# Masks added by VectorE in the instruction that finds the maximum, in the sink attention and in the window attention of a two-half transformer block

## The chip, the cores and the metric

The kernel runs on one core of a Trainium2 chip. The metric is device time in microseconds (us) of one execution of the whole program. The engines are called as the profile does: PE is TensorE, PEld its weight loads, DVE is VectorE, ACT is ScalarE, POOL is GpSimd, SP is SyncE.

## What is computed

The input is x, four sequences of 512 rows of width 128. The program runs a half step of a feed-forward layer (sink attention and a mixture of experts), then a layer with two attentions side by side and an MLP, then the second half step. Two places hold a masked softmax; their reference, cut to that:

```python
# window attention: 16 heads of width 8, blocks of 128 queries, own and previous block of keys
scores = einsum('bhnre,bhnse->bhnrs', qb, kc) / sqrt(E)
band = (s >= r + 1) & (s <= r + W)          # W = 128, the first block has its own keys alone
scores = where(mask, scores, -1e30)
attn = softmax(scores, axis=-1)
out = einsum('bhnrs,bhnse->bhnre', attn, vc)
# beside it, linear attention on features elu(q)+1, elu(k)+1, causal, in chunks of 128
```

The sink attention has 16 query heads of width 64 on 4 key heads, rotary positions, a window of 128 and for each head a learned sink value in the denominator of the softmax. Its mask has one key more (s >= r in the previous block).

## The kernel before

All tensors of a sequence (a "batch" below, four of them) stay in SBUF. Every engine runs an instruction list of its own, written out in Python; the order in a list is the order of the code, and semaphores tie the lists together (`wait_ge` before, `then_inc` after an instruction). No scheduler moves anything.

**Sink attention** (`sink_attention`, called for each half). For each batch a stage of products makes queries, keys and values: PE multiplies ten chunks (`products`), DVE applies the rotation in two instructions a chunk (`rope`, L450 and L452), DVE or POOL adds the two parts (L460, L576), ACT rounds the sum to float16 (L625) and POOL forms the low remainder (L568), which PE needs too, since scores are made of three float16 products. The values are rounded on ACT (L615), and DVE forms their low part (L473). Then comes `pairs`: 32 pairs of heads, 8 in each of the 4 blocks of 128 queries. Block 0 has 128 keys (narrow), the others 256 (wide). For pair n:

- PE, `score` (for two pairs at once): a matmul of the identity with the mask writes the mask into the PSUM bank (L757), then the score products add to it (L762). There are four score banks.
- DVE, `row_max`: one reduction over both heads, negated (L493). In iteration n of DVE's loop it is that of pair n + 1.
- ACT, `exps`: two exponentials, from the score bank with the negated maximum as bias into `probs`, which has two buffers (L639). ACT waits until PE has turned pair n - 2.
- PE, `turn`: transposes of the probabilities into PSUM (L778). ACT rounds them to float16 (L654), DVE forms the low part (`part_probs`, L500), PE multiplies with the values (`mix`, L797), DVE copies the result (`take`, L509).
- Once in a block: the sink's terms (L517 to L519), the scales (L526 to L529) on DVE, `scale_heads` on POOL (L584); in the next blocks PE turns the result (L701) and projects it (16 matmuls, L708), and DVE adds it to the output (L441).

**Window and linear attention** (`window_and_linear`, once) has the same shape with 32 pairs for each batch: PE `score` with one mask matmul for each pair (L1856) and one product for each head (L1858), two score banks; DVE `row_max` (L1503); ACT `exps` (L1729), `probs` with two buffers; PE `turn` (L1871); ACT copies (L1739); PE `mix` (L1888). In three pairs of eight PE also makes the sums of the linear attention (L1901, L1902), which DVE multiplies and reduces (L1513, L1520). PE's loop waits for the exponentials of pair n before it writes the scores of pair n + 2 into the same bank:

```python
for n in range(NP + 2):
    if n < NP:
        pe.wait_ge(probed, b * NP + n + 1)
    if n + 2 < NP:
        score(n + 2)
    if n < NP:
        turn(n)
```

DVE also computes the statistics of the next batch (L1381 to L1409) at pair 29 and its normalised rows at pair 31.

## Time and profile before

| | |
|---|---|
| median of 3 runs | 1709.0 us (1708.79 to 1709.67) |
| profiled execution, its own time | 1711.1 us |
| its span, first to last instruction | 1709.3 us |
| mean granted TensorE clock | 0.861 |
| busy in the span: PE, PEld | 1225.1 us (72%), 841.3 us (49%) |
| busy: DVE, ACT, POOL | 1114.2 us (65%), 819.2 us (48%), 697.2 us (41%) |
| row maximum of the sink attention, L493 | 256 instructions, 156.1 us |
| row maximum of the window attention, L1503 | 128 instructions, 78.5 us |

A busy time is the time in which an engine had at least one instruction at work. Two instructions on one engine overlap a little, so the distance between their starts is shorter than the duration of the first. "Idle before, released by" in a row is idle time of that engine and the engine whose signal ended it.

### The profile page before, as it was taken

What the parts mean: (1) busy time and instruction counts of PE and PEld (TensorE: products, weight loads), DVE (VectorE), ACT (ScalarE), POOL (GpSimd) and SP (SyncE); (2) the same over time, 40 slices, a digit from 0 to 9 for tenths busy, and PEclk for the clock granted to TensorE, in tenths of its full rate; (3) what the DMA queues carried; (4) which work ended last, traced back from release to release, by engine and by line L of the source; (5) the groups of instructions that cost most, each with busy time, mean ns of one, the idle gap of its engine ahead of it and who ended that gap; (6) DMA issues with size and microseconds to landing.
All of it is one profiled execution on the core that took longest, in us unless ns stands there. A gap on an engine that the chain in (4) does not pass through costs nothing. (4 is left out here: it accounts for less than half of the span.)

```text
span 1709.3 us, 32179 instructions
## 1 busy us (share of the span) xinstructions
PE 1225.1 (72%) x10323; PEld 841.3 (49%) x10324; DVE 1114.2 (65%) x2902; ACT 819.2 (48%) x1993; POOL 697.2 (41%) x746
## 2 busy tenths in 40 slices
PE   3699999983488707979797865699989973688500
PEld 1465656663266504646464543466666652466400
DVE  4888888866655436666767544888888857555322
ACT  1465656562444305757575631556565651444200
POOL 0715141410277556464734002524233310477475
PEclk9899999995599958989998977899999985699855
DMA  3500000000033811010100000000000000144722
GB/s 104 187 2 2 2 2 2 1 2 25 16 99 99 76 33 25 14 26 14 25 14 13 2 0 0 1 2 1 1 2 2 1 2 25 48 98 97 59 53 65
DMA packets 59899, 52.99 MB, mean 31 GB/s; under 512 B 13426, under 2 KB 51956, under 8 KB 59764
## 3 DMA queue, kind: packets, MB, share of 16 engines
q0 software_dynamic: 10240, 20.99, 7.8%
q1 hardware_dynamic: 47588, 29.16, 5.8%
q8 instruction: 81, 1.33, 0.3%
q10 hardware_dynamic: 1936, 1.07, 0.2%
q14 instruction: 54, 0.44, 0.1%
HBM read 33.36 MB, written 15.73 MB: 29 GB/s over the span
## 5 line engine op out<-in xcount | busy, mean ns | idle before, releaser
L639 ACT ACTIVATE f_probs<-bank,f_neg_max 128x256 f32<-128x256 f32 (+1 forms) x512 | 200.8, 450 | 60.1 <-DVE f_neg_max L493 59.7
L584 POOL TENSOR_TENSOR f_y<-f_raw,f_scale 128x1024 f32<-128x1024 f32 x32 | 60.9, 1903 | 387.9 <-DVE f_scale L529 387.9
L1116 POOL DMA_INDIRECT f_tile_rows<-rows,f_tile_tokens x192 | 184.1, 959 | 51.6 <-issue 50.3
L500 DVE TENSOR_TENSOR f_p_low<-bank,f_p_high 128x512 f16<-128x512 f32 (+1 forms) x256 | 158.1, 618 | 44.4 <-ACT f_p_high L654 43.3
L778 PE MATMUL bank<-const,f_probs 128*128 128x128 f32 x896 | 152.5, 289 | 20.3 <-ACT f_probs L639 20.0
L493 DVE TENSOR_REDUCE f_neg_max<-bank 128x2 f32<-128x512 f32 (+1 forms) x256 | 156.1, 614 | 1.9 <-PE bank L762 1.9
L654 ACT ACTIVATE f_p_high<-bank 128x512 f16<-128x512 f32 (+1 forms) x256 | 140.9, 550 | 32.9 <-PE bank L778 30.4
L1200 DVE COPY f_tile_actT<-bank 128x128 f32<-128x128 f32 x192 | 56.0, 292 | 137.6 <-PE bank L1164 134.5
L797 PE MATMUL bank<-f_v_low,f_p_high 128*128 128x65 f16 x896 | 111.1, 197 | 36.0 <-DVE f_p_low L500 35.4
L1159 PE MATMUL bank<-w_up,f_tile_rowsT 128*128 x384 | 136.0, 438 | 0.0
L1184 ACT ACTIVATE f_tile_rowsT<-bank,col 128x128 f32<-128x128 f32 x192 | 70.6, 368 | 120.8 <-PE bank L1152 117.4
L797 PEld LDWEIGHTS bank<-f_v_low,f_p_high 128*128 128x128 f16 x896 | 82.5, 98 | 76.3 <-DVE f_p_low L500 53.0
L1729 ACT ACTIVATE l_probs<-bank,l_neg_max 128x256 f32<-128x256 f32 (+1 forms) x256 | 100.8, 454 | 30.4 <-DVE l_neg_max L1503 30.2
L778 PEld LDWEIGHTS bank<-const,f_probs 128*128 128x128 f32 x896 | 99.1, 145 | 24.8 <-ACT f_probs L639 24.5
L797 PE MATMUL bank<-f_v_high,f_p_low 128*128 128x65 f16 x896 | 109.8, 196 | 0.0
L797 PE MATMUL bank<-f_v_high,f_p_high 128*128 128x65 f16 x896 | 108.7, 194 | 0.0
L1152 PE MATMUL bank<-const,f_tile_rows 128*128 128x128 f32 x192 | 61.4, 320 | 61.1 <-DMA f_tile_rows<-rows,f_tile_tokens 54.2
L1503 DVE TENSOR_REDUCE l_neg_max<-bank 128x2 f32<-128x512 f32 (+1 forms) x128 | 78.5, 619 | 40.8 <-PE bank L1858 39.8
L715 PE MATMUL bank<-f_hT,w_qk 128*128 128x512 f32 x160 | 87.8, 632 | 11.5 <-DVE f_rope_b L452 9.3
L568 POOL TENSOR_TENSOR f_k_low<-f_rope_a,f_k_high 128x512 f16<-128x512 f32 x16 | 18.5, 1158 | 177.3 <-ACT f_k_high L625 177.3
L625 ACT ACTIVATE f_q_high<-f_rope_a 128x512 f16<-128x512 f32 x64 | 40.3, 630 | 103.6 <-POOL f_rope_a L576 91.2
L1739 ACT ACTIVATE l_probs_T<-bank 128x512 f32<-128x512 f32 (+1 forms) x128 | 70.1, 548 | 34.8 <-PE bank L1871 32.9
(295 smaller groups left out, 3438.3 us busy)
## 6 DMA issues: line engine op xcount, KB each, us to landing
expert_rows<-f_tile_y SPq DMA_DIRECT2D x192, 64.0 KB
w_up<-in_L_ffn_W_up SPq DMA_DIRECT2D x2, 2048.0 KB, 12.0
f_tile_rows<-rows,f_tile_tokens POOLq DMA_INDIRECT x192, 2.6
rows<-f_rms_rows SPq DMA_DIRECT2D x8, 256.0 KB, 2.6
l_own_a<-l_dup SPq DMA_DIRECT2D x16, 128.0 KB, 2.3
l_fetched_rows<-expert_rows,l_slots POOLq DMA_INDIRECT x64, 2.6
f_c_rows<-expert_rows,route_slot POOLq DMA_INDIRECT x64, 2.5
out_dram<-x SPq DMA_DIRECT2D x1, 1024.0 KB, 5.1
```

Of the source, the lines that this page charges most:

```text
L493: dve.tensor_reduce(at, scores[n % 4][:, 0:2 * w].rearrange("p (h k) -> p h k", h=2), AX.X, ALU.max, negate=True).then_inc(maxed, 1)
L500: dve.tensor_tensor(p_low[:, n % 2, 0:m // P, :], turned[n % 2][:, 0:m].rearrange("p (j q) -> p j q", q=P), p_high[:, n % 2, 0:m // P, :], ...
L639: last = act.activation(probs[:, n % 2, h, 0:w], scores[n % 4][:, h * w:(h + 1) * w], ACT.Exp, bias=neg[:, blk, col:col + 1])
L654: act.activation(p_high[:, n % 2, 0:m // P, :], turned[n % 2][:, 0:m].rearrange("p (j q) -> p j q", q=P), ACT.Copy).then_inc(p_rounded, 1)
L715: pe.matmul(ba[:, :], g.w_qk[:, ch, :], hT[:, :], start=True, stop=True)
L778: last = pe.transpose(turned[n % 2][:, at:at + P], probs[:, n % 2, h, j * P:(j + 1) * P], ident)
L797: last = pe.matmul(av[:, q * VW:(q + 1) * VW], p[:, n % 2, h * nk + j, :], vv[at], start=j == 0 and i == 0, stop=j == nk - 1 and i == 2)
L1116: pool.indirect_dma_start(out=rows[:, j, :], out_offset=None, in_=g.rows_dram, in_offset=bass.IndirectOffsetOnAxis(ap=idx[:, j:j + 1], axi ...
L1159: pe.matmul(b_up[(r8 - 1) % 2][:, 0:2 * DFF], rowsT[:, (r8 - 1) % 2, :], up, start=True, stop=True).then_inc(upped, 1)
L1184: act.activation(rowsT[:, r8 % 2, :], b_rows[r8 % 2][:, 0:P], ACT.Copy, scale=c.col("ffn_w")).then_inc(x_ready, 1)
L1503: dve.tensor_reduce(neg[:, blk, pr, :], scores[n % 2][:, 0:2 * w].rearrange("p (h k) -> p h k", h=2), AX.X, ALU.max, negate=True).then_inc ...
L1729: last = act.activation(probs[:, n % 2, h, 0:w], scores[n % 2][:, h * w:(h + 1) * w], ACT.Exp, bias=neg[:, blk, pr, h:h + 1])
```

## The change

The masks leave PE. `row_max` becomes two custom DVE instructions, one for each head, which add the mask (bfloat16, in SBUF) to the scores (in PSUM), negate, write the negated masked scores into `probs` (float32, in SBUF) and take the minimum of them as accumulated output. ACT then takes the exponential in place in `probs`, with scale -1. Since DVE writes `probs`, the wait for the turn of an earlier pair moves from ACT to DVE. In the sink attention there are still two buffers; in the window attention three, the first two of which share storage with `z_tok` and `exps_tok`. In the window attention PE waits for the maximum of pair n, no longer for its exponentials, before it writes the scores of pair n + 2. In the sink attention the sum of the last rope chunk, the second low part of the values and the last addition to the output move behind the first two row maxima (`rope_rest`), ACT's rounding of the last chunk goes behind the exponentials of pair 1, and the first low part of the values moves by one place.

```diff
-        VALUES_MADE, VALUES_ADDED, VALUES_LOW = (3, 5), (4, 6), (6, 8)
+        VALUES_MADE, VALUES_ADDED, VALUES_LOW = (3, 5), (4, 6), 5
...
+                def rope_rest(b, tail):
+
+                    add_parts(b, NCH - 1)
+                    lower_values(b, 1)
+                    if tail is not None:
+                        add_proj(tail, EARLY)
...
                         dve.wait_ge(scored, b * NM + n // 2 + 1)
+                        if n >= 2:
+                            dve.wait_ge(p_turned, b * NP + n - 1)
                         w = keys(blk)
-                        at = neg[:, blk, 4 * k + half:4 * k + 4:2]
-                        dve.tensor_reduce(at, scores[n % 4][:, 0:2 * w].rearrange("p (h k) -> p h k", h=2),
-                                          AX.X, ALU.max, negate=True).then_inc(maxed, 1)
+                        mask = c.first[:, 0:w] if blk == 0 else c.band[:, 0:w]
+                        for h in range(2):
+                            col = 4 * k + half + 2 * h
+                            last = dve.tensor_tensor_reduce(out=probs[:, n % 2, h, 0:w], in0=scores[n % 4][:, h * w:(h + 1) * w], in1=mask,
+                                                            scale=-1.0, scalar=3.0e38, op0=ALU.add, op1=ALU.min,
+                                                            accum_out=neg[:, blk, col:col + 1])
+                        last.then_inc(maxed, 1)
...
+                        if n == 0:
+                            rope_rest(b, b - 1 if b else None)
...
                         act.wait_ge(maxed, b * NP + n + 1)
-                        if n >= 2:
-                            act.wait_ge(p_turned, b * NP + n - 1)
...
-                            last = act.activation(probs[:, n % 2, h, 0:w], scores[n % 4][:, h * w:(h + 1) * w], ACT.Exp,
+                            last = act.activation(probs[:, n % 2, h, 0:w], probs[:, n % 2, h, 0:w], ACT.Exp, scale=-1.0,
                                                   bias=neg[:, blk, col:col + 1])
...
+                        if n == 1:
+                            round_chunk(b, NCH - 1)
...
-                        for bank in banks:
-                            pe.matmul(bank[:, 0:2 * w], ident_bf, mask, start=True, stop=False)
```

The window attention has the same edit of `row_max` and `exps` with `n % 3`, the wait for `p_turned` from pair 3 on, and in PE's list:

```diff
-                        pe.matmul(bank[:, 0:2 * w], c.ident_bf, c.first if blk == 0 else c.h("band_x"), start=True, stop=False)
...
                     for n in range(NP + 2):
-                        if n < NP:
-                            pe.wait_ge(probed, b * NP + n + 1)
                         if n + 2 < NP:
+                            pe.wait_ge(maxed, b * NP + n + 1)
                             score(n + 2)
```

How the lists of instructions change at two places. First DVE in the sink attention, where the rope of a batch ends and its pairs begin (names without the number of the buffer; `ISA` with two results is the new instruction, `ISA f_neg_max 128x1` the read of its accumulator). Before:

```order
L460 TENSOR_TENSOR f_rope_a<-f_rope_a,f_rope_b 128x512 [waits ffn_rope_summed,ffn_rope_parts]
L473 TENSOR_TENSOR f_v_low<-f_hn,f_v_high 128x8x64 [waits ffn_v_rounded]
L450 SCALAR_TENSOR_TENSOR f_rope_a<-bank,qk_bias,const 128x512 [waits ffn_lowered,ffn_qk]
L452 SCALAR_TENSOR_TENSOR f_rope_b<-bank,qk_bias,const 128x512
L450 SCALAR_TENSOR_TENSOR f_rope_a<-bank,qk_bias,const 128x512 [waits ffn_lowered,ffn_qk]
L452 SCALAR_TENSOR_TENSOR f_rope_b<-bank,qk_bias,const 128x512
L460 TENSOR_TENSOR f_rope_a<-f_rope_a,f_rope_b 128x512 [waits ffn_rope_summed,ffn_rope_parts]
L493 TENSOR_REDUCE f_neg_max<-bank 128x2 [waits ffn_scored] x3
L500 TENSOR_TENSOR f_p_low<-bank,f_p_high 128x256 [waits ffn_p_rounded]
L428 TENSOR_TENSOR f_hn<-x,st_mean 128x512
L431 TENSOR_TENSOR f_hn<-f_hn,st_rr 128x512 [waits ffn_centred]
```

and now, from the last product of the rope on:

```order
L472 SCALAR_TENSOR_TENSOR f_rope_b<-bank,qk_bias,const 128x512
L508 ISA f_probs,f_neg_max<-bank,const_bf 128x128 [waits ffn_scored]
L508 ISA f_neg_max 128x1
L508 ISA f_probs,f_neg_max<-bank,const_bf 128x128
L508 ISA f_neg_max 128x1
L508 ISA f_probs,f_neg_max<-bank,const_bf 128x128 [waits ffn_scored]
L508 ISA f_neg_max 128x1
L508 ISA f_probs,f_neg_max<-bank,const_bf 128x128
L508 ISA f_neg_max 128x1
L449 TENSOR_TENSOR f_rope_a<-f_rope_a,f_rope_b 128x512 [waits ffn_rope_summed,ffn_rope_parts]
L453 TENSOR_TENSOR f_v_low<-f_hn,f_v_high 128x8x64 [waits ffn_v_rounded]
L508 ISA f_probs,f_neg_max<-bank,const_bf 128x128 [waits ffn_p_turned,ffn_scored]
```

The three maxima (a row with x3) were behind the sum L460 and the low part L473 was two chunks earlier; now four new instructions and four reads stand ahead of the sum (L449) and the low part (L453), and the third maximum has a wait for a turn.

Second PE in the window attention, at a wide pair. Before:

```order
L1792 MATMUL bank<-const,l_win_T 128x128 x3
L1856 MATMUL bank<-const_bf 128x512 [waits l_probs]
L1858 MATMUL bank<-l_own_a,l_dup 128x256 x2
L1871 MATMUL bank<-const,l_probs 128x128 [waits l_copied_odd,l_probs]
L1871 MATMUL bank<-const,l_probs 128x128 x3
L1888 MATMUL bank<-l_probs_T,l_vv 32x128 [waits l_unloaded,l_copied_odd,l_copied_even]
L1888 MATMUL bank<-l_probs_T,l_vv 32x128 x7
```

and now:

```order
L1818 MATMUL bank<-const,l_win_T 128x128 x3
L1883 MATMUL bank<-l_own_a,l_dup 128x256 [waits l_maxed]
L1883 MATMUL bank<-l_own_a,l_dup 128x256
L1896 MATMUL bank<-const,l_probs 128x128 [waits l_copied_odd,l_probs]
L1896 MATMUL bank<-const,l_probs 128x128 x3
L1913 MATMUL bank<-l_probs_T,l_vv 32x128 [waits l_unloaded,l_copied_odd,l_copied_even]
```

The mask matmul L1856 is gone, and the scores wait for the maximum (`l_maxed`) where the mask waited for the probabilities (`l_probs`); the turns behind them wait for the probabilities in both.

## Rows read from the trace of the kernel before

**Rows 1.** Windows; columns: stretch, length, busy us (instructions) of PE, PEld, DVE, ACT, POOL, clock

```profile
151.34:162.62 11.28, 9.77 (x104) 6.42 (x106) 8.33 (x23) 8.41 (x27) 1.87 (x2) 0.70 0.01 1
162.62:206.20 43.58, 40.71 (x574) 31.62 (x571) 37.01 (x84) 33.48 (x79) 5.71 (x3) 1.00 0.01 2
...
679.69:709.69 30.00, 29.91 (x289) 21.25 (x288) 20.63 (x41) 22.98 (x55) 22.41 (x37) 1.00 0.10 26
709.69:727.09 17.40, 13.71 (x125) 9.76 (x123) 11.44 (x41) 11.81 (x23) 0.00 (x0) 0.84 0.00 1
```

**Rows 2.** Waits of DVE, 151 to 210 us: us in total, times, longest

```profile
DVE f_p_low L500 <- ACT f_p_high L654: 5.3, 8, 1.2
DVE f_raw L509 <- PE bank L797: 3.8, 8, 0.9
```

**Rows 3.** Waits of all engines, 688 to 715 us, window attention

```profile
DVE l_neg_max L1503 <- PE bank L1858: 3.6, 5, 0.9
```

**Rows 4.** Timeline of PE, sink attention: start us, duration us, instruction

```profile
172.04 0.59 PE L757 MATMUL bank<-const_bf 128*128 128x512 bf16 x2
172.57 0.28 PE L762 MATMUL bank<-f_k_high,f_q_low 64*128 64x256 f16 x2
...
175.03 2.05 PE L708 MATMUL bank<-w_proj,f_yT 128*128 128x128 f32 x16
176.91 0.60 PE L778 MATMUL bank<-const,f_probs 128*128 128x128 f32 x4
```

**Rows 5.** Timeline of PE, window attention

```profile
693.13 0.38 PE L1856 MATMUL bank<-const_bf 128*128 128x512 bf16 x1
693.34 0.38 PE L1858 MATMUL bank<-l_own_a,l_dup 128*128 128x256 f16 x2
```

**Rows 6.** Timeline of DVE, wide pairs of the sink attention

```profile
183.91 0.43 DVE L509 COPY f_raw<-bank 128x260 f32<-128x260 f32 x1
184.25 0.68 DVE L500 TENSOR_TENSOR f_p_low<-bank,f_p_high 128x512 f16<-128x512 f32 x1
184.85 0.68 DVE L493 TENSOR_REDUCE f_neg_max<-bank 128x2 f32<-128x512 f32 x1
185.45 0.68 DVE L500 TENSOR_TENSOR f_p_low<-bank,f_p_high 128x512 f16<-128x512 f32 x1
```

**Rows 7.** DVE additions of 256 elements from PSUM: group by line, then timeline

```profile
L467 DVE TENSOR_TENSOR f_hn<-bank,row 128x256 f32<-128x256 f32 x12 | 4.5, 415 | 0.0
...
142.08 0.74 DVE L467 TENSOR_TENSOR f_hn<-bank,row 128x256 f32<-128x256 f32 x2
```

**Rows 8.** Timeline of DVE, accumulating instructions of the routing

```profile
393.32 0.29 DVE L961 SCALAR_TENSOR_TENSOR f_square<-u 128x128 f32<-128x128 f32 x1
393.54 0.08 DVE L961 DVE_READ_ACCUMULATOR f_square<-u 128x1 f32 x1
393.65 0.29 DVE L961 SCALAR_TENSOR_TENSOR f_square<-u 128x128 f32<-128x128 f32 x1
```

**Rows 9.** Groups of ACT by line and form, 60 to 400 us

```profile
L654 ACT ACTIVATE f_p_high<-bank 128x512 f16<-128x512 f32 x96 | 58.0, 604 | 13.1 <-PE bank L778 11.9
...
L625 ACT ACTIVATE f_q_high<-f_rope_a 128x512 f16<-128x512 f32 x24 | 15.1, 630 | 37.4 <-POOL f_rope_a L576 32.7 <-DVE f_rope_a L460 4.6
```

**Rows 10.** Timeline of DVE, end of the rope and first pairs of a batch

```profile
145.11 1.65 DVE L473 TENSOR_TENSOR f_v_low<-f_hn,f_v_high 128x512 f16<-128x512 f32 x1
...
149.57 1.51 DVE L460 TENSOR_TENSOR f_rope_a<-f_rope_a,f_rope_b 128x512 f32<-128x512 f32 x1
...
151.34 1.07 DVE L493 TENSOR_REDUCE f_neg_max<-bank 128x2 f32<-128x256 f32 x3
```

**Rows 11.** Timeline of PE, the last chunk of the rope

```profile
144.42 1.95 PE L708 MATMUL bank<-w_proj,f_yT 128*128 128x128 f32 x16
146.21 1.02 PE L715 MATMUL bank<-f_hT,w_qk 128*128 128x512 f32 x2
```

**Rows 12.** Timeline of GpSimd, the low parts of the last chunks

```profile
149.38 3.83 POOL L568 TENSOR_TENSOR f_q_low<-f_rope_a,f_q_high 128x512 f16<-128x512 f32 x3
```

More of the change, by code:

```diff
@@ L441, in add_proj, with add_parts, lower_values, rope @@
                     dve.tensor_tensor(at, misc[:, 0:n * D].rearrange("p (i d) -> p i d", d=D), at, ALU.add).then_inc(added, 1)
-                def rope(b, tail):
+                def add_parts(b, k):
+                    dve.wait_ge(roped_parts, b * NCH + k + 1)
+                    if k - 1 not in VECTOR_SUMS and k:
+                        dve.wait_ge(rope_summed, b * NCH + k)
+                    at = rope_a[:, k % ROPES, :]
+                    dve.tensor_tensor(at, at, rope_b[:, k % ROPES, :], ALU.add).then_inc(rope_summed, 1)
+                def lower_values(b, h):
+                    dve.wait_ge(v_rounded, b * 2 + h + 1)
+                    dve.tensor_tensor(v_low[:, 2 * h:2 * h + 2, :, 0:DH], biased, v_high[:, 2 * h:2 * h + 2, :, 0:DH],
+                                      ALU.subtract).then_inc(v_parted, 1)
+                def rope_rest(b, tail):
[3 more added lines that the diff above has]
+                        add_proj(tail, EARLY)
+                def rope(b):
                     for k, ch in enumerate(ORDER):
@@ L453, in rope @@
                                                  ALU.add, ALU.mult).then_inc(roped_parts, 1)
-                        if k in VECTOR_SUMS:
-                            dve.wait_ge(roped_parts, b * NCH + k + 1)
-                            if k - 1 not in VECTOR_SUMS and k:
-                                dve.wait_ge(rope_summed, b * NCH + k)
-                            at = rope_a[:, k % ROPES, :]
-                            dve.tensor_tensor(at, at, rope_b[:, k % ROPES, :], ALU.add).then_inc(rope_summed, 1)
+                        if k in VECTOR_SUMS and k < NCH - 1:
+                            add_parts(b, k)
                         if k in VALUES_ADDED:
@@ L549, in _ @@
                 rows_norm(0)
-                rope(0, None)
+                rope(0)
                 for b in range(NB - 1):
                     pairs(b, False)
-                    rope(b + 1, b)
+                    rope(b + 1)
                 pairs(NB - 1, True)
@@ L615, in round_values, with round_chunk @@
                     act.activation(v_high[:, 2 * h:2 * h + 2, :, 0:DH], biased, ACT.Copy).then_inc(v_rounded, 1)
+                def round_chunk(b, k):
+                    act.wait_ge(rope_summed, b * NCH + k + 1)
+                    dst = k_high[:, k, :] if k < KCH else q_high[:, k - KCH, :]
+                    act.activation(dst, rope_a[:, k % ROPES, :], ACT.Copy).then_inc(rope_rounded, 1)
                 def round_chunks(b, tail):
-                    for k in range(NCH):
+                    for k in range(NCH - 1):
                         if tail is not None:
@@ L762, in score @@
                                     last = pe.matmul(bank[:, h * w:(h + 1) * w], q[rows, 2 * k + h, blk * P:(blk + 1) * P],
-                                                     kk[rows, k // 2, (blk + 1) * P - w:(blk + 1) * P], start=False, stop=h == 1 and i == 2)
+                                                     kk[rows, k // 2, (blk + 1) * P - w:(blk + 1) * P], start=i == 0, stop=i == 2)
                         last.then_inc(scored, 1)
@@ L1501, in row_max @@
                         dve.wait_ge(scored, b * NP + n + 1)
+                        if n >= 3:
+                            dve.wait_ge(p_turned, b * NP + n - 2)
                         w = keys(blk)
-                        dve.tensor_reduce(neg[:, blk, pr, :], scores[n % 2][:, 0:2 * w].rearrange("p (h k) -> p h k", h=2),
-                                          AX.X, ALU.max, negate=True).then_inc(maxed, 1)
+                        mask = c.first[:, 0:w] if blk == 0 else c.h("band_x")[:, 0:w]
+                        for h in range(2):
+                            last = dve.tensor_tensor_reduce(out=probs[:, n % 3, h, 0:w], in0=scores[n % 2][:, h * w:(h + 1) * w], in1=mask,
+                                                            scale=-1.0, scalar=3.0e38, op0=ALU.add, op1=ALU.min,
+                                                            accum_out=neg[:, blk, pr, h:h + 1])
+                        last.then_inc(maxed, 1)
                     def multiply(m):
@@ L1870, in turn @@
                                 at = (h * nk + j) * P
-                                last = pe.transpose(turned[n % 2][:, at:at + P], probs[:, n % 2, h, j * P:(j + 1) * P], c.ident)
+                                last = pe.transpose(turned[n % 2][:, at:at + P], probs[:, n % 3, h, j * P:(j + 1) * P], c.ident)
                         last.then_inc(p_turned, 1)
```

32 lines of the change are left out of this document (12 added, 20 removed).

## The prediction, made before the changed kernel ran

> **What bounds the kernel now.** I read the page for the shape of the program first: VectorE (DVE) is 65% busy, TensorE (PE) 72%, ScalarE (ACT) 48%, but that is a mean over stages with different limits. The change touches three stages alone: the sink attention, which runs twice (about 65 to 387 us and 1052 to 1400 us of the span), and the window and linear attention once (about 641 to 988 us). So I then took the busy time of each engine inside them.
>
> In three wide blocks of the sink attention, 24 head pairs in 43.58 us, PE is busy 40.71, DVE 37.01 and ACT 33.48 us [rows 1]. PE is the tightest, DVE has 6.57 us to spare, 0.27 us for each pair. The waits of DVE there are for the rounded probabilities and for the mixed values, both of which come through PE [rows 2]. In two wide blocks of the window attention, 16 pairs in 30.00 us, PE is busy 29.91 us, thus all the time, DVE 20.63 and ACT 22.98 us. DVE waits there for scores [rows 3]. So PE bounds both stages, in the first with DVE close behind, in the second alone. The block with the statistics of the next batch is another matter: in 17.40 us PE is busy 13.71 us [rows 1].
>
> **What the change removes.** The mask matmuls. In the sink attention two of 512 columns stand ahead of the scores of two pairs: the first starts at 172.04, the first score at 172.57, so 0.53 us of PE for two pairs [rows 4], 6.4 us in the stretch of 43.58 us. In the window attention it is one for each pair, from 693.13 to 693.34, so 0.21 us [rows 5], 3.4 us in the stretch of 30.00.
>
> **What it adds.** A row maximum was one instruction of 512 elements on DVE. Now it is four: two additions with a minimum, of 256 elements each, and behind each the read of the accumulator. The occupancy of an instruction is the distance from its start to that of the next one in a stretch without waits. The old maximum: 184.85 to 185.45, 0.60 us [rows 6]. For the new one no row exists, so I build it. An addition of 256 elements from PSUM with an SBUF operand takes 0.415 us, and two in a row take 0.74 us together, so the second starts 0.33 us after the first [rows 7]. An accumulating instruction of 128 elements is followed by its read after 0.22 us and by the next instruction 0.11 us after that [rows 8]. The 128 further elements cost 0.133 us (half of the step from 0.415 at 256 to 0.68 at 512 elements [rows 6, 7]). Each new half is thus 0.22 + 0.133 + 0.11 = 0.463 us, a pair 0.926 us, against 0.60: **+0.326 us on DVE for each pair**. A narrow pair (first block of each batch) comes to twice 0.33 against 0.33 for the old maximum of 256 elements, the same step. Bounds: below, two starts of 0.33 with the reads free, 0.66 and +0.06; above, each of the four holds DVE for its whole duration, 2 x (0.415 + 0.08) = 0.99 and +0.39. I take 0.926, as the accumulating rows show the very form.
>
> PE and ACT do not gain: ACT reads the scores from SBUF now. The same rounding of 512 elements takes 630 ns from SBUF and 604 ns from PSUM [rows 9], so 0.05 us for a pair of exponentials, 1.2 us in 24 pairs on an engine with 10.1 us free there. That is hidden; without cover it would be 384 x 0.05 = 19 us.
>
> **The sum in the wide blocks of the sink attention.** DVE's work becomes 37.01 + 24 x 0.326 = 44.83 us, more than the 43.58 us that the three blocks take now, while PE falls to 34.3. DVE is the bound, and what it still idles comes on top. Mostly it idles behind one thing. The row maximum writes into the buffer of the probabilities, so it now waits until PE has turned the pair two before. Between two turns PE runs 16 matmuls of the projection, from 175.03 to 176.91, 1.88 us [rows 4]. Counted from the start of a row maximum: 0.93 for it, 0.60 for the low part, some 0.17 until PE mixes and 0.4 for the mixing (both my estimates), 1.88 for the projection, 0.6 for the turn and 0.1 for the signal make 4.7 us until the maximum three on may start; DVE's own work until there is two such maxima and two low parts, one copy of 0.34 [rows 6] and the sink's terms, some 0.36, 3.8 us in all. So 0.9 us in each of the two blocks that have a projection, and I add 0.7 for the rest: 2.5 us of idle. Period 47.3 instead of 43.6: **+3.75 us for a batch**.
>
> **The narrow block and the start of a batch.** The first row maximum starts at 151.34. Ahead of it stand the sum of the last rope chunk, from 149.57, and an addition to the output, 1.77 us together, which now come after the second maximum, so it can start at about 149.5. But the second low part of the values moves too. Before, it stood at 145.11 [rows 10], where DVE would have waited for PE's last chunk in any case (that one starts at 146.21 behind a projection [rows 11]), so its going saves nothing there; in its new place it costs 0.7 alone and up to 1.5 beside GpSimd, whose subtractions run from 149.38 [rows 12], say 0.9. From 149.5 DVE has 1.77 + 0.9 of moved work, the 8.33 us that it does in the 11.28 us of the narrow stretch [rows 1], 8 x 0.33 more for the new maxima, and 0.7 of idle: 14.3 us, to 163.8 instead of 162.62. **+1.2 us for a batch.** What is late there is the second block; ACT's last rounding, moved behind the second exponentials, feeds GpSimd's low part that the fourth scores need some 4 us later, so it hides.
>
> Two halves of four batches: 8 x (3.75 + 1.2) = **+39.6 us**.
>
> **Window attention.** The floor of PE falls from 30.00 to 26.6 us in the two blocks, and DVE's work rises from 20.63 to 20.63 + 16 x 0.326 = 25.8 us. Scores no longer wait for the exponentials two pairs back, only for the maximum, so PE can run ahead. With both engines near full, and DVE's work in lumps (multiply and reduce in three pairs of eight, the outputs in one), I take 27.8: -2.2. In the narrow block PE waits partly for the chain of maximum and exponentials; I take -0.8 from its masks. The block with the statistics is held by DVE's chain, so 0. Four batches, -3.0 each, and -1 at the last, which has no statistics: **-13 us**. Third probability buffer, shared storage and the wait ahead of the first maximum: 0, since DVE itself made what it waits for.
>
> Sum: +39.6 - 13 = +26.6 us on the profiled execution's 1711.1 us, 1737.7. That execution stands 2.1 us over the median of the runs shown, so **1736 us** against 1709.0. About 0.2%, 3.4 us, is what a measurement of this kernel can tell from no change.
>
> **The rivals.** *The new maximum is cheap* (faster). With x us more on DVE for a pair, the sink attention changes by 8 x (32x - 5.5), where 5.5 is the 6.57 - 2.5 us of idle given up and 1.4 of the narrow block's; with the window's -13 the total is zero at x = 0.22, a pair at 0.82 us. At the lower bound, x = 0.06, that formula gives -29 us, but then PE's shorter work decides, and I leave it -2.3 us a batch for the sink attention, -18, and -16 in the window: 1675 us. For it: reads might run beside the next instruction. Against: the rows of the accumulating form are evenly 0.33 us apart [rows 8].
>
> *DVE runs without gaps* (faster). The idle time of 2.5 us goes to nothing, as where DVE catches up after 182 us; sink +19, and the window gets to PE's floor, about -20, 1708 us. Against it: two buffers and a projection in between.
>
> *The row maximum is tied to the turn* (slower still). If in every pair, not in the projections alone, the maximum waits for the turn, and the low part behind it and so the mixing, the idle time stays at 6.57 us: 8 x (7.8 + 1.8) - 8 = +69, 1780 us. For it: without extra PE work the loop over two pairs, by the terms above, is 3.3 us where DVE needs 3.7; 0.4 us are enough to close it.
>
> *No overlap* (slower still). The upper bound, +0.39 for a pair, gives 8 x 32 x 0.064 = 16 us more: 1752 us. The Trainium skill has a rule to this effect (VectorE: DVE Perf Modes, The DRAIN you can't avoid): the next VectorE instruction starts only when the pipe is empty, so four instructions pay it four times. By that rule it would be this case; for built-in instructions the trace disagrees, a 0.68 us maximum being followed after 0.60 [rows 6].
>
> *The change does not do what it says*: the listing shows the maxima, no mask matmuls and the moved rows, so no chance of its own.
>
> **Chances.** Forecast 0.46 (its own range 1715 to 1755), cheap maximum 0.16, no gaps 0.14 (half of it within 0.2%), tied to the turn 0.12, no overlap 0.12. Faster by over 0.2%: 0.16 + 0.07 = 0.23; within: 0.07 and 0.01 of the forecast's edge = 0.08; slower 0.69. The range 1685 to 1765 leaves out most of the cheap case and most of the tied one, no more than 0.2.
>
> **What would show it.** Right: a new instruction of 256 elements of some 0.4 us and a read of 0.08, 0.93 us for a pair; DVE busy over 93% in the wide blocks of the sink attention and PE near 80% there; three blocks in 46 to 48.5 us; two blocks of the window in 27 to 28.5. Wrong: a pair under 0.82 us, DVE idle waiting for turns in every pair, or the window attention still at 30 us because its DVE work closes the loop.

## The result and the profile after

The changed kernel takes 1694.4 us (median; 1693.8 to 1694.9) where the kernel before takes 1709.2 in the same series: a ratio of 0.9913, 95% interval 0.9896 to 0.993. It is **faster by 0.9%**; the forecast was slower by 27 us. The sign was wrong; the measured time lies in the low part of the stated range of 1685 to 1765. The profiled execution took 1694.85 us by its own time and 1693.1 us in its span, 16.2 us less than before, at a mean granted clock of 0.857.

The page of the changed kernel: total busy times, then the groups that carry the change (line, engine, operation, count; busy us and mean ns of one; idle before, releaser).

```profile
PE 1175.4 (69%) x9939; PEld 808.2 (48%) x9940; DVE 1134.2 (67%) x4054; ACT 840.4 (50%) x1993; POOL 693.1 (41%) x746
...
L508 DVE CUSTOM_DVE_ANT_0 f_probs<-bank,const_bf 128x256 f32<-128x256 f32 (+1 forms) x512 | 178.1, 386 | 27.5 <-PE bank L798 25.6
L517 DVE TENSOR_TENSOR f_p_low<-bank,f_p_high 128x512 f16<-128x512 f32 (+1 forms) x256 | 158.3, 618 | 18.1 <-ACT f_p_high L675 17.3
...
L1528 DVE CUSTOM_DVE_ANT_0 l_probs<-bank,const_bf 128x256 f32<-128x256 f32 (+1 forms) x256 | 87.0, 386 | 23.6 <-PE bank L1883 23.1
```

The new instruction is L508 (sink attention) and L1528 (window attention). PE is busy 50 us less, VectorE only 20 us more.

The windows that answer to [rows 1], same columns: the narrow stretch of batch 1 from the first new maximum, its three wide blocks, and two window blocks.

```profile
145.85:160.11 14.26, 11.04 (x116) 7.55 (x116) 11.31 (x52) 9.08 (x27) 1.77 (x2) 0.64 0.01 3
160.11:203.78 43.67, 36.87 (x542) 29.20 (x543) 38.98 (x153) 34.88 (x79) 5.71 (x3) 1.00 0.01 2
675.01:703.19 28.18, 27.45 (x274) 19.28 (x273) 21.81 (x89) 23.65 (x56) 22.88 (x37) 1.00 0.12 30
```

The wide blocks take 43.67 us, as before (43.58). The window blocks take 28.18 for 30.00, with PE at 97%. VectorE has 38.98 us of work in the wide blocks, not 44.83. Why, the timeline of VectorE shows (start us, duration us, instruction):

```profile
181.87 0.68 DVE L517 TENSOR_TENSOR f_p_low<-bank,f_p_high 128x512 f16<-128x512 f32 x1
182.47 0.42 DVE L508 CUSTOM_DVE_ANT_0 f_probs<-bank,const_bf 128x256 f32<-128x256 f32 x1
182.81 0.08 DVE L508 DVE_READ_ACCUMULATOR2_ANT f_neg_max<- 128x1 f32 x1
182.81 0.42 DVE L508 CUSTOM_DVE_ANT_0 f_probs<-bank,const_bf 128x256 f32<-128x256 f32 x1
183.15 0.08 DVE L508 DVE_READ_ACCUMULATOR2_ANT f_neg_max<- 128x1 f32 x1
183.15 0.69 DVE L517 TENSOR_TENSOR f_p_low<-bank,f_p_high 128x512 f16<-128x512 f32 x1
```

The durations are those forecast, 0.42 and 0.08 us. But each read starts together with the instruction behind it: the starts are 182.47, 182.81, 183.15, 0.34 us apart, and a pair of maxima occupies VectorE for 0.68 to 0.69 us, not 0.926. Against 0.60 before that is +0.09 a pair, 2.2 us in the 24 pairs, and 37.01 + 2.2 = 39.2 is close to the 38.98 that the window shows.

Waits in the same wide blocks, PE's first, then VectorE's (us in total, times, longest):

```profile
PE bank L818 <- DVE f_p_low L517: 7.0, 12, 1.3
```

```profile
DVE f_probs L508 <- PE bank L798: 1.7, 4, 0.5
DVE f_p_low L517 <- ACT f_p_high L675: 1.7, 4, 0.6
DVE f_raw L526 <- PE bank L818: 0.6, 1, 0.6
```

The wait for the turn (L798) is there, and small. No engine is full: PE 84%, VectorE 89%, and PE waits 7.0 us for the low part of the probabilities.

ScalarE, groups by form: exponentials of 256 elements from SBUF.

```profile
L660 ACT ACTIVATE f_probs<-f_probs,f_neg_max 128x256 f32<-128x256 f32 x384 | 173.5, 500 | 52.4 <-DVE f_neg_max L508 52.4
```

The same exponentials from PSUM, in the kernel with the sink attention of before (e10 below):

```profile
L655 ACT ACTIVATE f_probs<-bank,f_neg_max 128x256 f32<-128x256 f32 x384 | 161.1, 476 | 39.3 <-DVE f_neg_max L503 39.3
```

24 ns more each, 0.05 a pair, as forecast.

Where the 16.2 us of the span went, by the starts of the first rope instruction, the last sink's terms and the unloads of the window attention: sink attention -1.8 in the first half (338.5 to 336.7) and -0.5 in the second; window attention -10.35 between its first and last unload (293.35 to 283.00; an unload copies a block's output out of PSUM) and -2.7 between the sink attention and the first unload; the rest -0.8. Of these 2.7 us, 0.6 lie behind the window's first score; 2.1 lie ahead of it, where the experts and the steps around them stand, and that stretch is 1.8 us shorter in e8 below too, whose window attention is the old one.

### The profile page after: what moved, and what is told of

Same layout as the page of the kernel before. It is cut to its first block and busy times, and to the rows that moved or that the text cites. A ratio compares the mean times of both kernels' runs of the same rounds, so it can differ in the third digit from the quotient of the medians.

```text
span 1693.1 us, 32560 instructions
## 1 busy us (share of the span) xinstructions
PE 1175.4 (69%) x9939; PEld 808.2 (48%) x9940; DVE 1134.2 (67%) x4054; ACT 840.4 (50%) x1993; POOL 693.1 (41%) x746
## 5 line engine op out<-in xcount | busy, mean ns | idle before, releaser
L660 ACT ACTIVATE f_probs<-f_probs,f_neg_max 128x256 f32<-128x256 f32 (+1 forms) x512 | 216.8, 473 | 76.3 <-DVE f_neg_max L508 75.7
L508 DVE CUSTOM_DVE_ANT_0 f_probs<-bank,const_bf 128x256 f32<-128x256 f32 (+1 forms) x512 | 178.1, 386 | 27.5 <-PE bank L798 25.6
L798 PE MATMUL bank<-const,f_probs 128*128 128x128 f32 x896 | 156.9, 294 | 9.8 <-ACT f_probs L660 8.6
L675 ACT ACTIVATE f_p_high<-bank 128x512 f16<-128x512 f32 (+1 forms) x256 | 135.1, 528 | 17.9 <-PE bank L798 17.7
L1755 ACT ACTIVATE l_probs<-l_probs,l_neg_max 128x256 f32<-128x256 f32 (+1 forms) x256 | 108.3, 474 | 36.6 <-DVE l_neg_max L1528 36.4
L798 PEld LDWEIGHTS bank<-const,f_probs 128*128 128x128 f32 x896 | 101.3, 148 | 16.0 <-ACT f_probs L660 14.8
L1528 DVE CUSTOM_DVE_ANT_0 l_probs<-bank,const_bf 128x256 f32<-128x256 f32 (+1 forms) x256 | 87.0, 386 | 23.6 <-PE bank L1883 23.1
L470 DVE SCALAR_TENSOR_TENSOR f_rope_a<-bank,qk_bias,const 128x512 f32<-128x512 f32 x80 | 59.5, 744 | 48.6 <-PE bank L739 48.0
L1896 PE MATMUL bank<-const,l_probs 128*128 128x128 f32 x448 | 77.3, 291 | 18.3 <-ACT l_probs L1755 17.7
```

The source lines that it names most:

```text
L508: last = dve.tensor_tensor_reduce(out=probs[:, n % 2, h, 0:w], in0=scores[n % 4][:, h * w:(h + 1) * w], in1=mask, scale=-1.0, scalar=3.0e3 ...
L660: last = act.activation(probs[:, n % 2, h, 0:w], probs[:, n % 2, h, 0:w], ACT.Exp, scale=-1.0, bias=neg[:, blk, col:col + 1])
L675: act.activation(p_high[:, n % 2, 0:m // P, :], turned[n % 2][:, 0:m].rearrange("p (j q) -> p j q", q=P), ACT.Copy).then_inc(p_rounded, 1)
L798: last = pe.transpose(turned[n % 2][:, at:at + P], probs[:, n % 2, h, j * P:(j + 1) * P], ident)
L1528: last = dve.tensor_tensor_reduce(out=probs[:, n % 3, h, 0:w], in0=scores[n % 2][:, h * w:(h + 1) * w], in1=mask, scale=-1.0, scalar=3.0e3 ...
L1755: last = act.activation(probs[:, n % 3, h, 0:w], probs[:, n % 3, h, 0:w], ACT.Exp, scale=-1.0, bias=neg[:, blk, pr, h:h + 1])
```

## The experiments

Times are medians, ratios those to the kernel before in the same series, with intervals. "Three wide blocks" is the distance from the sink's terms of block 0 to those of block 3 in batch 1 (43.58 before, 43.67 changed), "window" that from the first to the last unload (293.35, 283.00), "sink" that from the first rope instruction to the last sink's terms of the first half (338.5, 336.7).

| kernel | us | ratio [interval] | wide blocks | sink | window |
|---|---|---|---|---|---|
| changed | 1694.4 | 0.9913 [0.9896, 0.993] | 43.67 | 336.7 | 283.0 |
| e1 no masks | 1675.2 | 0.9798 [0.9782, 0.9815] | 41.83 | 331.8 | 273.7 |
| e2 masks back | 1717.5 | 1.0048 [1.0032, 1.0065] | 45.42 | 342.4 | 294.2 |
| e3 pad on VectorE | 1728.6 | 1.0113 [1.0096, 1.013] | 46.70 | 349.8 | 289.0 |
| e4 three buffers | 1685.2 | 0.9865 [0.9848, 0.9881] | 42.79 | 331.8 | 283.2 |
| e5 old tail | 1707.3 | 0.9981 [0.9968, 0.9993] | 43.68 | 342.0 | 283.9 |
| e7 built-in form | 1697.7 | 0.9921 [0.99, 0.9943] | 43.53 | 336.9 | 283.6 |
| e8 tail alone | 1703.5 | 0.9953 [0.9937, 0.997] | 43.57 | 333.8 | 293.5 |
| e9 waits inside | 1726.0 | 1.0087 [1.0066, 1.0109] | 47.14 | 352.1 | 283.7 |
| e6 three buffers, relaxed wait | 1683.9 | 0.986 [0.9837, 0.9883] | 42.77 | 331.5 | 283.1 |
| e10 window alone | 1687.8 | 0.9881 [0.9866, 0.9896] | 43.56 | 334.3 | 282.6 |
| e11 e6, residual split | 1681.4 | 0.984 [0.9824, 0.9855] | 42.78 | 329.4 | 283.9 |
| e12 e10, residual split | 1682.1 | 0.9843 [0.983, 0.9857] | 43.6 | 331.0 | 282.8 |

### The masks on PE: e1 and e2

e1 is the kernel before without its mask matmuls and with nothing in their place, so it applies no mask and only its times count; e2 is the changed kernel with the mask matmuls put back ahead of the scores, so both engines add the mask.

```diff
-                        for bank in banks:
-                            pe.matmul(bank[:, 0:2 * w], ident_bf, mask, start=True, stop=False)
```

> The kernel before with the mask matmuls of both attentions left out and nothing else changed (no mask is applied, so the softmax runs over all keys of the two blocks). It shows what PE's relief is worth alone. Measures: S, the three wide blocks of the sink attention, from the sink's terms of block 0 to those of block 3 (43.58 us before, 43.67 after); W, two wide blocks of the window attention between unloads (30.00 before, 28.18 after). Theory A (PE bounds both stages, as the prediction had it): S falls to about 41, W to 26.9, the total by 35 to 45 us, to some 1670. Theory B (in the sink attention a loop of latencies over PE, ACT and DVE sets the pace, so matmuls that PE does while it would wait anyway are worth nothing): S stays within 0.7 of 43.6, W to 26.9, total 1687 to 1694.

> The changed kernel with the mask matmuls put back on PE in both attentions; VectorE still adds the masks, so they are added twice. It shows what VectorE's new work costs alone. Theory A (PE's relief pays for VectorE's new work in the sink attention): S rises from 43.67 to 45.5 or more, W from 28.2 to 30 or more, total 1720 or more. Theory B (PE's relief is worth nothing in the sink attention): S stays within 0.7 of 43.7, W goes to 30, total 1706 to 1712.

What the mask matmuls cost comes out twice: 43.58 - 41.83 = 1.75 us in three wide blocks of the old kernel (e1), 45.42 - 43.67 = 1.75 in the new (e2). The 6.4 us of PE that the prediction counted there, by the distance between starts, were thus worth a quarter of themselves; PE's busy time falls by 4.0 (40.71 to 36.70 in e1). The other side is 43.67 - 41.83 = 1.84 us, for the new maximum with its exponentials and its wait. The two cancel. Both totals and both times of the wide blocks lie between the two theories of the expectations, nearer to A. In the window attention e1's 19.6 us are the whole price of its masks; the changed kernel gets 10.35 of them.

### More work on VectorE: e3

A copy of 140 elements from the score bank ahead of each row maximum, in both attentions, with no reader. Before it stands a wait for the maximum of two pairs back, as the copy has two buffers.

```diff
+                        if b or n >= 2:
+                            dve.wait_ge(maxed, b * NP + n - 1)
+                        dve.tensor_copy(spare[:, n % 2, :], scores[n % 4][:, 0:PAD])
```

> The changed kernel with one copy of 140 elements from the score bank on VectorE ahead of each row maximum in both attentions, some 0.22 us, which makes a pair cost what the prediction charged (0.92 instead of 0.69 us). Theory A (VectorE's time sets the pace of the sink attention, and only the price of the new maximum was wrong): S rises by 24 x 0.22 = 5.3 minus what idle time is given up, to 47 to 49 us; the sink attention costs some 45 to 60 us more in all, total 1740 to 1755. Theory B (VectorE has slack of 0.2 us for each pair, a latency loop decides): S rises by less than 2 us, total under 1715.

```profile
171.25 0.29 DVE L509 COPY f_spare<-bank 128x140 f32<-128x140 f32 x1
171.46 0.42 DVE L513 CUSTOM_DVE_ANT_0 f_probs<-bank,const_bf 128x256 f32<-128x256 f32 x1
```

The copy occupies 0.21 us, so the pair costs 0.90, close to my 0.926. The total is 1728.6 us, under theory A's 1740 to 1755. 24 x 0.21 = 5.0 us of work lengthen the wide blocks of batch 1 by 3.0 (2.7 to 3.8 in the batches other than the first of each half). So the effect of VectorE's time was judged well where a pair costs 0.9; it does not cost that.

### What the price hangs on: e7 and e9

The accumulating instructions of the kernel before [rows 8] have a wait on their own semaphore between them (the code waits for `squares` ahead of each but the first). e7 uses that built-in form in place of the custom one, without the wait; its masks and maxima are left out. e9 keeps the custom one and gives the sink attention's maxima such waits.

```diff
-                            last = dve.tensor_tensor_reduce(out=probs[:, n % 2, h, 0:w], ...
+                            last = dve.scalar_tensor_tensor(probs[:, n % 2, h, 0:w], scores[n % 4][:, h * w:(h + 1) * w], 1e-9, mask,
+                                                            ALU.mult, ALU.max, accum_out=neg[:, blk, col:col + 1])
```

```diff
+                            if h == 0:
+                                last.then_inc(halved, 1)
+                                dve.wait_ge(halved, b * NP + n + 1)
                         last.then_inc(maxed, 1)
+                        dve.wait_ge(maxed, b * NP + n + 1)
```

> The changed kernel with the custom instruction replaced by the built-in accumulating one (scalar_tensor_tensor with accum_out, the form of the rows from which the prediction took its price), on the same operands and without waits in between. It leaves out the masks and the maximum (it scales by 1e-9, takes the larger of that and the mask, and accumulates), so only its times count. Theory D (the 0.11 us from the read to the next instruction in the rows of the routing were the wait of each for its predecessor's semaphore there, which the prediction overlooked): a half costs 0.35 us here too, a pair 0.69, S 43.7, total 1692 to 1697. Theory E (the read of the built-in form holds VectorE, that of the custom form does not): a half costs 0.46, a pair 0.92, and the total is near e3's 1728.

> The changed kernel with VectorE waiting for its own semaphore behind each of the two new instructions of a pair in the sink attention, as the accumulating rows of the routing do. Theory D: the distance from one half to the next becomes 0.46 us, a pair 0.92, as the prediction had it; S rises to 46 to 48 as with the padding, the sink attention costs 30 to 36 us more than in the changed kernel, total 1722 to 1731. Theory E: the waits change nothing, 1694.

Timeline of VectorE in e7:

```profile
180.66 0.42 DVE L508 SCALAR_TENSOR_TENSOR f_probs<-bank,const_bf 128x256 f32<-128x256 f32 x1
181.00 0.09 DVE L508 DVE_READ_ACCUMULATOR f_probs<-bank,const_bf 128x1 f32 x1
181.00 0.42 DVE L508 SCALAR_TENSOR_TENSOR f_probs<-bank,const_bf 128x256 f32<-128x256 f32 x1
181.34 0.09 DVE L508 DVE_READ_ACCUMULATOR f_probs<-bank,const_bf 128x1 f32 x1
```

and in e9:

```profile
179.61 0.42 DVE L509 CUSTOM_DVE_ANT_0 f_probs<-bank,const_bf 128x256 f32<-128x256 f32 x1 [0.61 <-PE bank L803]
179.96 0.08 DVE L509 DVE_READ_ACCUMULATOR2_ANT f_neg_max<- 128x1 f32 x1
180.07 0.42 DVE L509 CUSTOM_DVE_ANT_0 f_probs<-bank,const_bf 128x256 f32<-128x256 f32 x1
180.42 0.08 DVE L509 DVE_READ_ACCUMULATOR2_ANT f_neg_max<- 128x1 f32 x1
180.54 0.69 DVE L522 TENSOR_TENSOR f_p_low<-bank,f_p_high 128x512 f16<-128x512 f32 x1
```

Without a wait the built-in form is followed after 0.34 us too: its read starts with the next instruction and adds nothing. With the wait the custom form takes 0.46 a half, 0.93 a pair: to the hundredth what I had built from [rows 8]. And the wide blocks of e9 take 47.14 us, where I had forecast 47.3. VectorE's waits for turns are in them, two of 0.6 us, where I had two of 0.9:

```profile
DVE f_probs L509 <- PE bank L803: 1.2, 2, 0.6
```

So the form was the right one to look at, and what I took for the price of the read was the wait between the instructions.

### The buffers: e4 and e6

e4 gives the sink attention a third probability buffer (in `rope_b`, idle then) and puts back PE's wait for the exponentials in the window attention; e6 is e4 with the changed kernel's relaxed wait.

```diff
-        probs = sb("probs", [P, 2, 2, 2 * P])
+        two = sb("probs", [P, 2, 2, 2 * P])
+        probs = [two[:, 0], two[:, 1], rope_b[:, 0, :].rearrange("p (h k) -> p h k", h=2)]
...
-                        if n >= 2:
-                            dve.wait_ge(p_turned, b * NP + n - 1)
+                        if n >= 3:
+                            dve.wait_ge(p_turned, b * NP + n - 2)
```

> The changed kernel with a third buffer of probabilities in the sink attention (rope_b's first buffer, unused in that stage), so that the row maximum waits for the turn of three pairs back; and in the window attention PE waits for the exponentials of pair n again, not for its maximum, before the scores of pair n + 2. Theory C (the wait that moved from ScalarE to VectorE keeps the sink attention at its old time): S falls from 43.67 to 42 or less. Theory A (VectorE's work and the projection on PE set it): S falls by less than 0.6. Window: if the relaxed wait brought part of the gain, W rises from 28.2 to 28.8 or more; if the mask matmuls brought it alone, W stays at 28.2.

> The changed kernel with a third probability buffer in the sink attention too; the window attention keeps the changed kernel's relaxed wait. By e4 the third buffer is worth 0.9 us in three wide blocks of the sink attention and some 9 us in all, while the wait on the maxima in the window attention was worth 0.3 us in two blocks at most. Theory T (the wait for the turn two pairs back costs the sink attention, the relaxed wait little): 1684 us (1681 to 1686), three wide blocks 42.8 us, two window blocks 28.0 us, thus within 3 us of e4. Rival (the relaxed wait carries a good part of the window's gain): over 4 us faster than e4, 1680 or less, with the window attention the place of it.

The wait of the maximum for the turn of two pairs before costs 0.88 us in three wide blocks, between the 0.6 and 1.7 us that the two theories of e4 had as their marks, and 5.0 in the first half's sink attention. The relaxed wait of PE is worth nothing that can be measured: e4 and e6 agree in total (0.9865, 0.986) and in the window attention (283.2, 283.1). Most of the 5.0 us lies around the narrow blocks. In batch 1 of the changed kernel VectorE waits there for turns,

```profile
DVE f_probs L508 <- PE bank L798: 2.2, 3, 0.9
```

and in e6 it has no such wait there.

### The moved rows: e5, e8, and the window alone: e10

e5 puts `rope_rest` back ahead of the first maximum, ScalarE's last rounding back into the rope stage, and the window attention back to two buffers; e8 is the kernel before with the moved rows alone; e10 adds the window attention of the changed kernel to e8. e5's edit:

```diff
+                    rope_rest(b, b - 1 if b else None)
                     row_max(0)
...
-                        if n == 0:
-                            rope_rest(b, b - 1 if b else None)
...
```

> The changed kernel with the end of the rope stage as before (sum of the last chunk, second low part of the values and last addition to the output ahead of the first row maximum, ScalarE's rounding of the last chunk in the rope stage; the second low part still at the end, not at its old place two chunks earlier), and in the window attention two buffers of probabilities with the wait for the turn of two pairs back. N, from the sink's terms of block 3 to those of block 0 of the next batch: 41.96 41.63 37.87 us in the changed kernel, 40.87 40.18 39.02 before. The prediction held the move to be worth little and the second low part in a critical place to cost 0.7 to 1.5. If that holds, N changes by less than 1 us and the total by less than 5; if the move hides work, N rises by 2 or more and the total by 12 or more. S stays at 43.67. Window: if the third buffer matters, W rises from 28.0 by 0.5 or more; else it stays.

> The kernel before with only the move of the end of the rope stage behind the first two row maxima (all of the changed order on VectorE and ScalarE, masks on TensorE, reductions and two buffers as before). The prediction: -1.8 us of earlier start against 0.9 for the low part and what is late in its place, so N changes by less than 1 us and the total by less than 6 us either way. Rival: the move hides the rope's last steps under the first pairs, N falls by 1.5 or more and the total by 10 or more. S stays at 43.58, the window attention at its times before.

> The mask addition by VectorE in the window attention alone: the sink attention has the mask matmuls, the old maximum and the old exponentials of the kernel before, with the moved rows of its start. If the stages add up, this is e8 (1703.5) with the window attention's part of the changed kernel, 10.4 us between the first and the last unload and up to 2.7 before the first: 1691 to 1694 us, the same as the changed kernel's 1694.4 within 3 us, since in the sink attention what PE loses and what DVE gains were worth the same (three wide blocks 43.6 us in both). Rival (the masks on VectorE help the sink attention's start and its narrow blocks, where e1 and the changed kernel cannot be told apart by the wide blocks alone): more than 4 us slower than the changed kernel, with the narrow stretches longer.

By the ratios: the moved rows alone -8.0 us (0.9953), the window attention on top -12.3 (0.9881), the masks of the sink attention on top of that **+5.5** (0.9913; the intervals of e10 and the changed kernel only touch, but the traces say the same, 334.3 to 336.7 in the first half and 333.8 to 336.4 in the second). Sum -14.8, the measured difference. The +5.5 does not come from the wide blocks (43.56 and 43.67 in batch 1) but from the stretches around the narrow block, 41.96, 41.63 and 37.87 us in the first half for 40.58, 40.48 and 37.02 in e10. With the third buffer the same masks on VectorE cost nothing: in e6 the sink attention takes 331.5 and 332.5 us, less than e10's 334.3 and 333.8. So what makes them a loss is the wait for the turn. Undoing the moved rows inside the changed kernel costs 11.6 us in total (0.9981), of which the traces show 5.3 and 4.0 in the two sink attentions and 0.9 in the window attention, which lost its third buffer. The moved rows thus gained more than the first theory of e5 and e8 allowed and less than the second asked. e10 came out faster than its expectation, by 3 us.

### Batch 0 and GpSimd: e11 and e12

In batch 0 the three wide blocks grew, from 43.6 to 47.3 us in the changed kernel and 48.7 in e8. Most of it goes back to one row, the first of the sink's terms. VectorE, then GpSimd, in the changed kernel:

```profile
70.88 2.95 DVE L534 TENSOR_TENSOR f_den<-f_neg_max,row 128x16 f32<-128x16 f32 x1
```

```profile
69.27 4.52 POOL L290 TENSOR_TENSOR u<-u,row 128x2048 f32<-128x2048 f32 x1
```

An addition of 16 elements takes 2.95 us and ends at 73.83, GpSimd's instruction at 73.79. In the other batches it takes 0.17. In fourteen such places of seven kernels it takes 2.1 to 4.0 us and ends 0.03 to 0.04 us behind GpSimd's instruction. The maxima and low parts beside the same GpSimd work, with one operand in PSUM, keep their 0.42. The Trainium skill has the rule (SBUF — State Buffer, Who interferes with whom): a VectorE instruction with two SBUF inputs and a GpSimd instruction that reads SBUF share a port, and the later one waits until the first has ended. By that rule shorter GpSimd instructions shorten the wait. e11 cuts the three residual instructions of e6 into four pieces each, e12 those of e10.

```diff
-    pool.tensor_tensor(u, u, plus.unsqueeze(1).broadcast_to(wide), ALU.add).then_inc(sem, 1)
+    for at in cuts:
+        last = pool.tensor_tensor(g.u[:, at, :], g.u[:, at, :], plus.unsqueeze(1).broadcast_to(wide), ALU.add)
+    last.then_inc(sem, 1)
```

> e6 (third probability buffer in the sink attention) with GpSimd's three residual instructions of 2048 elements cut into four pieces of 512 each. In the first batch of each half one VectorE instruction with two SBUF operands, the first of the sink's terms, takes 2.95 us instead of 0.17 in the changed kernel and ends 0.04 us behind GpSimd's instruction of 4.52 us. Theory P (such an instruction waits until the GpSimd instruction that is under way has ended): with pieces of about 1.1 us it takes 1.3 us at most, the three wide blocks of batch 0 fall from 47.2 us to some 45 or less, and the total by 3 to 5 us: 1679 to 1681 us where e6 had 1684. Rival (the delay is a share of bandwidth, or VectorE would wait there for something else): the row or the rows around it lose the same time in pieces, and batch 0 and the total stay within 1.5 us of e6, 1683 to 1685.

> The same cut of GpSimd's residual in e10 (masks added by VectorE in the window attention alone, sink attention with mask matmuls and the moved rows). There the same instruction takes 4.02 us in batch 0 of the first half and 3.73 in the second. Theory P: 1.3 us at most each, 4 to 6 us less in all, 1682 to 1684 us where e10 had 1688. Rival: within 1.5 us of e10.

Timeline of VectorE in e11:

```profile
70.01 1.10 DVE L543 TENSOR_TENSOR f_den<-f_neg_max,row 128x16 f32<-128x16 f32 x1
71.15 1.18 DVE L544 TENSOR_SCALAR f_sink_args<-f_den 128x16 f32<-128x16 f32 x1
```

The row falls to 1.10 us, but the instruction behind it, which reads SBUF alone too, now meets the next piece and takes 1.18 instead of 0.17. In e12 four rows share the delay: 0.46 us for the first of the sink's terms, 0.96 for the second, and

```profile
72.57 1.13 DVE L544 TENSOR_TENSOR f_den<-f_raw,f_sink_exps 128x16 f32<-128x16 f32 x1
73.73 1.19 DVE L545 TENSOR_TENSOR f_den<-f_den,f_sink_exps 128x16 f32<-128x16 f32 x1
```

So the rival of e11 is half true, the rows around lose time in pieces; but four short delays, 3.1 us together, lengthen e12's blocks by 3.0, where e10's single one of 3.9 lengthened them by 5.7. The wide blocks of batch 0 fall from 47.2 to 44.9 (e11) and from 49.3 to 46.6 (e12), the sink attention by 2.1 and 3.3 us in the first half, 3.2 and 3.3 in the second. In total e12 gains 6.5 us on e10 by the ratios, its intervals apart; e11's 3.4 on e6 lies inside theirs. Both end at 0.984, 26 to 27 us under the kernel before, so with a third buffer and the cut residual the masks of the sink attention can be added on either engine.

## Why the prediction was wrong

**The price of a pair of maxima: the step that failed.** Forecast 0.926 us, measured 0.69; the sign turned on this, as the prediction's sum had the total break even at 0.82. The 0.11 us between the read and the next instruction in [rows 8] belongs to a wait that the code has there and `row_max` has not (e7, e9). The prediction named this, "reads might run beside the next instruction", and put 0.16 on it. The evenness of the rows, which I held against it, says nothing: every one of them had the wait. The lower bound of 0.66 was the nearer end.

**The upper bound.** *No overlap* did not happen. By the Trainium skill's rule (VectorE: DVE Perf Modes, The DRAIN you can't avoid) instructions of 0.42 us would start at least 0.42 us apart; they start 0.34 apart. The same section says too that a next instruction which is not held starts earlier, and another section of the page (Two Vector instructions with no wait between them) that an accumulating instruction is two instructions. With both the traces of e7 and of the changed kernel agree. A wait on VectorE's own semaphore behind each costs 0.12 us (e9).

**The wide blocks.** Forecast 47.3 us, measured 43.67. At the forecast price the sum for VectorE held: e9 gives 47.14, and 2.4 us over 38.98 + 24 x 0.24 = 44.7 us of work and waits for itself, where I had 2.5, with 1.2 us for turns where I had 1.8. At the true price a second step failed: the idle time is 4.69, not 2.5, and the cheap case was sized wrong too, at -2.3 us a batch for the sink attention and 1675 us. PE's relief was also too large: its busy time is 36.87 us, not the 34.3 that taking off the distances between starts gave (36.70 in e1, where nothing else changed). What PE's masks gave back in the wide blocks, 1.75 us, the new maximum took, 1.84. Of the latter 0.88 is the wait for the turn (e4); the rest, 0.96, is left for the longer maximum and exponentials, which no run takes apart. *Tied to the turn* was thus true in kind and 0.9 us in size, where that case had 4 more.

**The narrow block and the start.** Forecast +1.2 a batch. In batch 1 the first maximum comes 1.89 us earlier behind the batch before (forecast 1.8), and the stretch from there takes 14.26 us for 11.28 (forecast 14.3), so +1.09. The sum was right by luck. The moved rows take 1.5 us, not 2.7, since GpSimd is not at work beside them, and the eight maxima add 0.7 and not 2.6. Two things fill up the rest. VectorE is idle for 14.26 - 11.31 = 2.95 us, as long as before, not 0.7, of which 2.2 are waits for turns. And a row of the next batch's normalisation, which took 0.68 us before, now meets a GpSimd instruction:

```profile
148.99 1.31 DVE L428 TENSOR_TENSOR f_hn<-x,st_mean 128x512 f32<-128x512 f32 x1
```

But this batch does not stand for the others: in the last batch, with no rows of a next one to normalise, the stretch gets 1.15 us shorter, and in batch 0, with no addition to the output, the start gains 7.2 and the wide blocks lose 3.7. Over both halves the moved rows gained 8 us (e8), where I had charged 9.6 for them and the narrow maxima. I had looked at one batch of four.

**Window attention.** Forecast -13, measured -11.0 in the trace from its first score to its last unload (10.35 and 0.6) and -12.3 in total by e10 against e8. The two blocks shrank by 1.8, 1.7, 2.4 and 2.7 (forecast 2.2), the three blocks with the statistics by 0.0 on the mean (forecast 0; one shrank by 0.4, the others grew by 0.2). VectorE's work came to 21.81, not 25.8, the same wrong price. That it did no harm here is luck in part: PE is busy 97% of the time.

**ScalarE** was right in size: +1.4 us in the wide blocks (forecast 1.2). That it is hidden, no run shows by itself.

**The signs to look for.** The new instruction's 0.4 us and the read's 0.08 came, and so did the window's 28.2. VectorE's 93% (89), PE's 80% (84; the prediction's own sum, 34.3 of 47.3, would be 73%), the 46 to 48.5 us and the pair of 0.93 did not.

What stays open: why e3's and e9's added work on VectorE shows at 0.6 of its size, and why the stretch between the first sink attention and the window's first score, where the experts lie and which no edit aims at, takes 284.3 us (e6) to 289.9 (before). Steps of a few us in a total can come from there; those above that rest on the stretches of the traces do not.

## What to carry to other kernels

A price read from the distance between two instructions includes whatever wait the code has between them: look in the code before it is taken over, and keep both readings apart in the forecast when the total turns on it. When work moves from an engine at 93% to one at 85%, ask for both sides what a microsecond is worth, as neither gives its full value: here 6.4 us less on PE by the distances, 2.2 more on VectorE and a wait that moved along to VectorE came out as nothing in the wide blocks. A wait that moves with the work has a price of its own: a third buffer took this wait away, and 8 us of the total with it. And look at the first and the last turn of a loop, where a moved row meets other neighbours.

## What the runs showed of the hardware

- An accumulating VectorE instruction of 256 elements, PSUM and SBUF in, takes 0.42 us and its read 0.08, but they hold the engine for 0.34 together when nothing waits between, and 0.46 with a wait on their own semaphore.
- A VectorE addition of 16 elements with both operands in SBUF took 2.1 to 4.0 us beside a GpSimd instruction of 4.5 us, and ended with it, where it takes 0.17 alone; with GpSimd's instruction cut into pieces of 1.2 us, it took 1.10, and rows behind it 0.96 to 1.19.
- Exponentials of 256 elements take 500 ns from SBUF and 476 from PSUM.
